# A scan's state product as three f32r products, with its operands split on ScalarE and VectorE

### What does this kernel compute?

```python
proj = hidden_states @ in_proj_w.T                      # gate, x, B, C, dt
xBC = silu(conv(xBC) + conv_b)
...
xdt = xc * dtc[..., None]
scores = einsum('bclhn,bcshn->bchls', Cc, Bc) * Lmat
Ydiag = einsum('bchls,bcshp->bclhp', scores, xdt)
decay_states = exp(cs[..., -1:] - cs)
states = einsum('bclhn,bchl,bclhp->bchpn', Bc, decay_states, xdt)
...                                                     # new = carry * chunk_decay + states
Yoff = einsum('bclhn,bchpn,bchl->bclhp', Cc, prev, exp(cs))
Y = Ydiag + Yoff + x * D
yg = Y * silu(gate)
rstd = rsqrt(mean(square(yg by group)) + EPS)
out = (yg * rstd) * norm_w
return out @ out_proj_w.T
```

### What was edited?

The x decayed to the chunk's end (xdtd, made by GpSimd) and the turned B are split into a rounded part and a rest, and the state product becomes three f32r products. ScalarE rounds xdtd after it has rounded y and before y's square; VectorE makes its rest after the output sum; VectorE rounds B and makes its rest as it copies it from PSUM. xdtd and its parts have one buffer each, where xdtd had two. To make room, the ones of the sum of squares shrink from 128 columns to one, the partial sums are made in place in ysq, and sqs lies over the triangle of ones.

```diff
-        xdtd = sb("xdtd", [P, 2, HC])
+        xdtd = sb("xdtd", [P, HC])
+        xdhi = sb("xdhi", [P, HC], F32R)
+        xdlo = sb("xdlo", [P, HC], F32R)
-        btok = sb("btok", [P, 2, P])
+        bhi = sb("bhi", [P, 2, P], F32R)
+        blo = sb("blo", [P, 2, P], F32R)
...
-                pe.matmul(sq_ps, sqs[:], ones, start=True, stop=True).then_inc(sq_mm, 1)
+                pe.matmul(sq_ps, sqs, one, start=True, stop=True).then_inc(sq_mm, 1)
...
                 if leaves(sl):
-                    pe.wait_ge(xdtd_up, n_leave(sl) + 1)
-                    pe.wait_ge(btok_up, sl.s * U + sl.k // 2 + 1)
+                    pe.wait_ge(xd_lo, n_leave(sl) + 1)
+                    pe.wait_ge(b_lo, sl.s * U + sl.k // 2 + 1)
                     if sl.q0 > 0:
                         pe.wait_ge(st_up, n_leave(sl))
-                    pe.matmul(st_ps[:], btok[:, sl.k // 2 % 2], xdtd[:, r], start=True, stop=True).then_inc(st_mm, 1)
+                    c = sl.k // 2 % 2
+                    split3(st_ps[:], lambda _: bhi[:, c], lambda _: blo[:, c], lambda _: xdhi[:], lambda _: xdlo[:],
+                           1, True, True).then_inc(st_mm, 1)
...
                 act.activation(yhi[:], v, ACT.Copy).then_inc(y_hi, 1)
-                act.wait_ge(sq_part, START + sl.n())
+                now = sl.at(1)
+                if now.cur and leaves(now):
+                    decayed_hi(now)
+                if sl.q0 > 0:
+                    if sl.k % 2 == 1:
+                        act.wait_ge(sq_half, 2 * (sl.s * U + sl.k // 2) + 1)
+                    else:
+                        act.wait_ge(sq_sum, sl.s * U + sl.k // 2)
                 act.activation(ysq[:], v, ACT.Square).then_inc(y_sq, 1)
+
+            def decayed_hi(sl):
+                act.wait_ge(xdtd_up, n_leave(sl) + 1)
+                act.wait_ge(st_mm, n_leave(sl))
+                act.activation(xdhi[:], xdtd[:], ACT.Copy).then_inc(xd_hi, 1)
...
-                if sl.q0 >= 2:
-                    pool.wait_ge(st_mm, n_leave(sl) - 1 if sl.k >= 2 else LEAVE * sl.s)
-                pool.tensor_tensor(heads(xdtd[:, r]), heads(xdt[:, r]), dend[:, r].unsqueeze(2).to_broadcast([P, HH, HD]),
+                if sl.q0 > 0:
+                    pool.wait_ge(xd_lo, n_leave(sl))
+                pool.tensor_tensor(heads(xdtd[:]), heads(xdt[:, r]), dend[:, r].unsqueeze(2).to_broadcast([P, HH, HD]),
                                    ALU.mult).then_inc(xdtd_up, 1)
...
-                pool.tensor_tensor(sq2[:], ysq[:, 0:2], ysq[:, 2:4], ALU.add).then_inc(sq_part, 1)
+                pool.tensor_tensor(ysq[:, 0:2], ysq[:, 0:2], ysq[:, 2:4], ALU.add).then_inc(sq_part, 1)
...
+            def decayed_lo(sl):
+                dve.wait_ge(xd_hi, n_leave(sl) + 1)
+                dve.wait_ge(st_mm, n_leave(sl))
+                dve.tensor_tensor(xdlo[:], xdtd[:], xdhi[:].bitcast(F32), ALU.subtract).then_inc(xd_lo, 1)
...
-                dve.tensor_copy(btok[:, sl.k // 2 % 2], btok_ps).then_inc(btok_up, 1)
+                c = sl.k // 2 % 2
+                dve.tensor_copy(bhi[:, c], btok_ps).then_inc(b_hi, 1)
+                dve.wait_ge(b_hi, sl.s * U + sl.k // 2 + 1)
+                dve.tensor_tensor(blo[:, c], btok_ps, bhi[:, c].bitcast(F32), ALU.subtract).then_inc(b_lo, 1)
...
                 if sl.older and sl.k % 2 == 1:
                     add_out(sl.at(-2))
+                if sl.cur and leaves(sl):
+                    decayed_lo(sl)
```

More of the change, by code:

```diff
@@ L104, in build @@
         ysq = sb("ysq", [P, HT, P])
-        sqs = sb("sqs", [P, P])
-        sq2 = sb("sq2", [P, 2, P])
         ms, rstd = sb("ms", [P, 1]), sb("rstd", [P, 1])
         mhalf = sb("mhalf", [P, U])
-        const = sb("const", [P, 3 * P + 1])
-        ident, tri, ones, a_col = (const[:, 0:P], const[:, P:2 * P], const[:, 2 * P:3 * P],
-                                   const[:, 3 * P:3 * P + 1])
+        const = sb("const", [P, 2 * P + 2])
+        ident, tri, one, a_col = (const[:, 0:P], const[:, P:2 * P], const[:, 2 * P:2 * P + 1],
+                                  const[:, 2 * P + 1:2 * P + 2])
+        sqs = tri
         dtb = sb("dtb", [P, 1])
         scl = sb("scl", [P, 4])
-        start = sb("start", [P, 16])
+        start = cend[:, :, :].rearrange("p a b -> p (a b)")
         stats = sb("stats", [P, U, 6])
@@ L156, in build @@
         input_ps = (st_ps, out_ps, y_ps, xT_ps)
-        scores_ps, btok_ps, sq_ps = misc_ps[:, 0:P], misc_ps[:, P:2 * P], xT_ps[:, 0:P]
+        scores_ps, btok_ps, sq_ps = misc_ps[:, 0:P], misc_ps[:, P:2 * P], xT_ps[:, 0:1]
         const_ld, wdt_ld, scale_ld = sem("const_ld"), sem("wdt_ld"), sem("scale_ld")
@@ L180, in build @@
         o_hi, o_lo = sem("o_hi"), sem("o_lo")
-        x_tr, scores_mm, btok_up, xdt_up, xdtd_up = (sem("x_tr"), sem("scores_mm"), sem("btok_up"),
-                                                     sem("xdt_up"), sem("xdtd_up"))
+        x_tr, scores_mm, xdt_up, xdtd_up = sem("x_tr"), sem("scores_mm"), sem("xdt_up"), sem("xdtd_up")
+        b_hi, b_lo, xd_hi, xd_lo = sem("b_hi"), sem("b_lo"), sem("xd_hi"), sem("xd_lo")
         seg_masked, seg_exp, cdec_exp, dend_arg, dend_exp, cend_up, seg_up, cdec_up = (
@@ L574, in prepare @@
                         pe.wait_ge(seg_up, sl.n())
-                        pe.wait_ge(btok_up, sl.s * U + u)
+                        pe.wait_ge(b_lo, sl.s * U + u)
                     pe.transpose(btok_ps, bc[p][:, 0, tok], ident)
@@ L851, in slot @@
                     gated(sl.at(-1))
+                elif sl.q0 == 0:
+                    decayed_hi(sl)
                 if sl.next and not decays_first and sl.q0 >= 0:
@@ L964, in squares @@
                 pool.wait_ge(y_sq, START + sl.n() + 1)
-                pool.tensor_tensor(sq2[:], ysq[:, 0:2], ysq[:, 2:4], ALU.add).then_inc(sq_part, 1)
+                pool.tensor_tensor(ysq[:, 0:2], ysq[:, 0:2], ysq[:, 2:4], ALU.add).then_inc(sq_part, 1)
                 pool.wait_ge(sq_part, START + sl.n() + 1)
                 if hf == 0:
-                    pool.tensor_tensor(sqs[:], sq2[:, 0], sq2[:, 1], ALU.add).then_inc(sq_half, 1)
+                    pool.tensor_tensor(sqs, ysq[:, 0], ysq[:, 1], ALU.add).then_inc(sq_half, 1)
                 else:
-                    pool.tensor_tensor(sqs[:], sqs[:], sq2[:, 0], ALU.add).then_inc(sq_half, 1)
+                    pool.tensor_tensor(sqs, sqs, ysq[:, 0], ALU.add).then_inc(sq_half, 1)
                     pool.wait_ge(sq_half, 2 * u + 2)
-                    pool.tensor_tensor(sqs[:], sqs[:], sq2[:, 1], ALU.add).then_inc(sq_sum, 1)
+                    pool.tensor_tensor(sqs, sqs, ysq[:, 1], ALU.add).then_inc(sq_sum, 1)
             def slot(sl):
@@ L1242, in mean_square @@
                 dve.wait_ge(acc_up, START + u)
-                dve.tensor_scalar(ms[:], sq_ps[:, 0:1], 1.0 / GC, EPS, ALU.mult, ALU.add).then_inc(ms_up, 1)
+                dve.tensor_scalar(ms[:], sq_ps, 1.0 / GC, EPS, ALU.mult, ALU.add).then_inc(ms_up, 1)
             def add_out(sl):
@@ L1321 @@
     nw = f(L0_attn_norm_w).reshape(G, XT, P).transpose(0, 2, 1)
-    const = np.concatenate([np.eye(P), np.triu(np.ones((P, P))), np.ones((P, P)), -np.arange(1.0, NH + 1)[:, None]],
+    const = np.concatenate([np.eye(P), np.triu(np.ones((P, P))), np.ones((P, 1)), -np.arange(1.0, NH + 1)[:, None]],
                            axis=1).astype(np.float32)
```

### Where does the old version spend its time?

One profiled execution on the slowest core, in us unless ns is written; L12 is line 12 of the kernel. 1 busy time (PEld: TensorE's weight loads), 2 busy tenths in 40 slices (PEclk: granted clock), 3 DMA queues, 4 the chain that ended last, 5 costly groups with the idle time before them and its releaser, 6 DMA issues.

```text
span 1644.6 us, 28739 instructions
## 1 busy us (share of the span) xinstructions
PE 1611.1 (98%) x9824; PEld 1281.9 (78%) x9824; DVE 1372.5 (83%) x1970; ACT 1189.9 (72%) x2343; POOL 1060.1 (64%) x1051
## 2 busy tenths in 40 slices
PE   6999999999999999999999999999999999999989
PEld 5777777787777878777787777878778787777767
DVE  6779696988969798795987969799796978969797
ACT  4676868677686867867677686877868777686863
POOL 3366675667667576674767667576675657667573
PEclk9999999999999999999999999999999999999989
DMA  4743423434333243433333233243433334342321
GB/s 136 206 129 109 134 87 106 135 105 136 96 121 120 93 136 98 135 116 124 136 105 131 100 114 125 94 131 102 137 115 97 114 104 142 109 137 86 127 78 39
DMA packets 105744, 191.09 MB, mean 116 GB/s; under 512 B 28673, under 2 KB 32129, under 8 KB 105345
## 3 DMA queue, kind: packets, MB, share of 16 engines
q1 hardware_dynamic: 105600, 189.26, 35.7%
HBM read 183.45 MB, written 5.77 MB: 115 GB/s over the span
## 4 chain that ended last, share of the span: by engine, by line
PE 92%; DVE 3%; ACT 2%; issue 2%; POOL 1%; DMA 0%; SPq 0%; DVEq 0%; ACTq 0%; POOLq 0%
PE proj_ps L465 47%; PE out_ps L465 21%; PE y_ps L594 8%; PE st_ps L607 6%; PE y_ps L599 5%; PE xT_ps L570 3%; PE xT_ps L557 1%; PE misc_ps L577 1%; DVE olo L1193 1%; ACT seg L795 0%; PE misc_ps L576 0%; POOL wlo L905 0%; DMA acc<-in_x 0%; ACT whi L712 0%; ACT ohi L811 0%
## 5 line engine op out<-in xcount | busy, mean ns | idle before, releaser
L905 POOL TENSOR_TENSOR wlo<-wraw,whi 128x512 fp32r<-128x512 f32 x288 | 369.3, 1298 | 208.2 <-ACT whi L712 205.6
L465 PE MATMUL proj_ps<-hThi,whi 128*128 128x512 f32 x1152 | 466.1, 405 | 4.5 <-DVE bc L1147 3.0
L465 PE MATMUL proj_ps<-hThi,wlo 128*128 128x512 f32 x1152 | 451.1, 392 | 0.0
L465 PE MATMUL proj_ps<-hTlo,whi 128*128 128x512 f32 x1152 | 449.8, 390 | 0.0
L795 ACT ACTIVATE seg<-seg,dtcs 128x128 f32<-128x128 f32 x1024 | 314.4, 391 | 60.0 <-POOL seg L937 59.8
L965 POOL TENSOR_TENSOR sq<-ysq 128x256 f32<-128x256 f32 x128 | 124.8, 975 | 296.8 <-ACT ysq L776 296.8
L1147 DVE SCALAR_TENSOR_TENSOR xs<-proj_ps,par,xs 128x511 f32<-128x511 f32 (+2 forms) x384 | 286.4, 746 | 13.7 <-ACT xs L741 4.6
L465 PEld LDWEIGHTS proj_ps<-hThi,whi 128*128 128x128 f32 x1152 | 217.0, 188 | 51.0 <-POOL wlo L905 5.7
L465 PEld LDWEIGHTS proj_ps<-hThi,wlo 128*128 128x128 f32 x1152 | 216.7, 188 | 48.1
L465 PEld LDWEIGHTS proj_ps<-hTlo,whi 128*128 128x128 f32 x1152 | 217.3, 189 | 41.9 <-issue 0.7
L465 PE MATMUL out_ps<-ohi,yhi 128*128 128x512 f32 x512 | 232.1, 453 | 0.4 <-issue 0.4
(11 more groups left out here) (182 smaller groups left out, 2819.9 us busy)
## 6 DMA issues: line engine op xcount, KB each, us to landing
wraw<-in_w SPq DMA_DIRECT2D x288, 256.0 KB, 2.9
csb<-cs_scratch SPq DMA_DIRECT2D x128, 512.0 KB, 4.2
oraw<-in_ow SPq DMA_DIRECT2D x122, 256.0 KB, 2.8
out<-acc SPq DMA_DIRECT2D x7, 256.0 KB, 2.0
xs<-in_ow SPq DMA_DIRECT2D x6, 256.0 KB, 3.8
acc<-in_x SPq DMA_DIRECT2D x4, 256.0 KB, 3.7
acc<-in_x SPq DMA_DIRECT2D x1, 1024.0 KB, 7.3
hT_scratch<-ohi SPq DMA_DIRECT2D x1, 1024.0 KB, 5.0
```

What stands on the lines that cost most here:

```text
L465: last = pe.matmul(out, a(kt), m(kt), start=start and kt == 0 and i == 0, stop=stop and kt == n_k - 1 and i == 2)
L905: pool.tensor_tensor(wlo[:, j % RING], wraw[:, j % RING], whi[:, j % RING].bitcast(F32), ALU.subtract).then_inc(w_lo, 1)
```

### How long did it take before?

| | before |
|---|---|
| median of 3 runs | 1646.25 us (1646.16 to 1646.5) |
| the profiled execution | 1646.42 us |
| its span | 1644.6 us |
| TensorE matmul busy | 1611.1 us (98%) |
| VectorE busy | 1372.5 us (83%) |
| ScalarE busy | 1189.9 us (72%) |
| GpSimd busy | 1060.1 us (64%) |
| granted TensorE clock, mean | 0.995 |

### Did it help?

New time over old: 1.049, so slower.

| | before | after |
|---|---|---|
| median | 1646.22 us (4 runs, 1646.16 to 1646.5) | 1726.62 us (4 runs, 1725.25 to 1729.01) |
| ratio, 95% interval | 1 | 1.049 (1.0471 to 1.0508) |
| span of the profiled execution | 1644.6 us | 1725.2 us |
| granted TensorE clock, mean | 0.995 | 0.993 |

The change makes the kernel 80.4 us slower, 5 us in each of the 16 steps. The granted clock is the same within 0.2%, so the time is not lost there.

A forecast was written before the change was run, and what follows sets the result against it. TensorE was taken to bound the kernel where the change acts: 35 us from state products plus 7 us from sums of squares could go, 42 us; VectorE's pace left 16 us, giving 1630 us, range 1606 to 1650.

The forecast's parts named there:

- slots 0, 1 and 5 keep their gain: Outside slots 2 to 4, these slots and tiles without convolution keep TensorE's gain; about 1.0 us per step, 16 us in all.
- VectorE sets the pace in slots 2 to 4 and eats the gain and a little more: With two convolved tiles per slot, ylo spacing grows from 11.1 to 11.9 us, eating three state products' gain and slightly more.
- the margins of 0.2 and 0.6 us: Remainder ready before the state product: about 899.3 against 899.49 in slot 2, about 911.1 against 911.71 in slot 3.
- The gain of a product, 0.36 us: State product on TensorE: three f32r products, 0.69 us, replace one f32 product, 1.05 us; 96 times, 35 us.
- The sum of squares, 7 us: On TensorE, one column instead of 128 halves its 0.22 us, 64 times, 7 us.
- The way to the other side: VectorE and ScalarE lag over slots 0 to 4; TensorE waits over 1 us in three slots; near 1655 us; slower 0.15.

### Why was the prediction wrong?

The prediction was 1630 us, faster by 1%; the kernel took 1726.6 us, slower by 4.9%.

The main cause of the outcome: making the rounded part and the rest of xdtd costs 94.2 us, and all else in the change, the three f32r products above all, gives back 13.8 us. With the parts made only once in the whole kernel it took 1632.4 us; with all of them 1726.6 us. Of the 94.2 us, 41.2 us are one wait per step: at the end of a step ScalarE stands 2.88 us in front of its copy until GpSimd has made slot 0's xdtd, with a full list behind it. With the copy and the subtraction of slot 0 fed from xdt, which is ready earlier, the kernel took 1685.5 us. The other 53.1 us are the work itself: from there, without VectorE's subtraction it took 1655.8 us, without ScalarE's copy 1671.2 us.

**The step that failed: slots 0, 1 and 5 keep their gain.** The prediction looked at the new work in slots 2 to 4, where VectorE's list has no gaps, and took the slots around them as free. It priced ScalarE's copy by its length, 0.62 us, which was right (0.618 us), and put the wait for its input at nothing, without a reason. In slot 0 the input is late: GpSimd has two weights' rests and a mask in front of xdtd, and those rests wait for ScalarE's own rounding of the weights. xdtd could have been made from 1003.97 us on and was begun at 1013.73 us, 9.8 us later. ScalarE's next yhi came 3.5 us later (18.85 us behind the last one, 15.36 us before), which is the 2.88 us of the wait and about the 0.62 us of the copy, and slots 0 and 1 grew from 22.98 to 26.50 us, 3.5 us again. Even with the wait taken away slot 1 took 11.53 us, 10.77 us before. Of the three slots only slot 5 kept a gain, 0.17 us. Before the change nobody needed xdtd before the state product, so the same lateness on GpSimd cost nothing (in a slot 0 of the kernel before xdtd was done at 970.51 us, and the product began at 974.02 us). Whether xdtd further ahead in GpSimd's list would take the wait away is open: no run moved it.

**VectorE sets the pace in slots 2 to 4 and eats the gain and a little more.** This was right in part, and its size too small. The ylo of slots 2 and 3 came 11.67 us apart, 11.9 us was forecast. But the margins of 0.2 and 0.6 us that the prediction counted between the rest and the product were gone as well: with the wait taken away TensorE still stood 43.0 us in front of the state product for the rest, and slots 1 to 4 were 3.3 us per step longer than in the kernel without parts (52.30 against 48.99 us), 53 us in 16 steps. The forecast let VectorE take a little over the gain of three products. Nor is it VectorE alone: without the subtraction 29.7 us of the 53.1 us came back, and the other 23.4 us stay with ScalarE's copy alone. In slot 2 of that run the product waits 0.40 us for the copy and the turning of the next x 0.31 us for VectorE, whose convolutions start later; in slot 4 the sum of squares is late.

**The gain of a product, 0.36 us.** Measured 0.15 us: 0.90 us on the chain against 1.05 us, so 14 us for 96 products and not 35 us. From the chain time of one product behind the scan's products the prediction subtracted three times the even spacing of products in the middle of a run, 0.23 us. Behind the scan's products the first of the three lasts 0.1 us longer than the next two (505 against 400 and 398 ns); the rest of the 0.21 us was not taken apart.

**The sum of squares, 7 us.** The forecast was half of 0.22 us, 64 times. The product with one column does hold the chain only 0.12 us, but the twelve products behind it hold it 2.87 us instead of 2.75 us, so the chain gains nothing.

**The way to the other side.** The prediction named VectorE and ScalarE falling behind and TensorE waiting for the rest or for the sum of squares, ending near 1655 us. Both waits are there: slot 4 is 1.2 us longer, of which TensorE waits 0.30 us for the rest and 0.70 us for the inputs of the sum of squares, which come behind copy, square and GpSimd's sums. With the wait at the step's end taken away this way alone ends at 1685.5 us, so its price was too low too.

With the square put ahead of the copy in slots 1 to 5 the kernel took 1723.7 us, with an interval that overlaps that of the 1726.6 us. Slots 1, 3 and 4 gained 0.90 us together and slot 2 lost 0.61 us, so little hangs on the order of the two.

Of the 53.1 us, 9.1 us came back only with both copy and subtraction gone, mostly in slot 2: it took 0.9 us longer than without parts when the subtraction alone was left and 1.07 us when the copy alone was. What stays open is the rest of that 1.07 us, of which two waits make 0.71 us.

### What carries over to other kernels?

An instruction put into an in-order list can cost its length plus the wait for its latest input, and where no slack takes them up it passes both to all that stands behind it. Here 0.62 us of copy came with 2.88 us of wait. So look in the trace for when that input is ready in every slot, above all where steps meet, not only in the busiest ones, and ask whether the engine that makes it is itself waiting for yours. Price a shorter TensorE operation by the chain time of the same operation in the same place, not by the spacing in the middle of a long run. When the new operands must be made by engines whose lists are full, compare their work with the gain first: here 0.15 us per product stood against 0.62 us on ScalarE and at least 0.68 us on VectorE.

### What did the runs show of the hardware?

Three f32r products of 128x512 behind the scan's products held the chain 0.90 us, 0.21 us more than three times the 0.23 us at which they follow each other, so they save 0.15 us on one f32 product of 1.05 us and not 0.36 us. Going from 128 columns to one in the sum of squares took 0.10 us from that product on the chain (0.22 to 0.12 us) and put 0.12 us on the twelve products behind it (2.75 to 2.87 us).
